# Experts' weights fetched two passes ahead and at mid pass, and the attention's row norm made by GpSimd from the fourth pass on

## What was changed

The raw weights are fetched at step 7 of a pass for the unit two ahead, where they were fetched at step 14 for the unit one ahead, and the weights of unit 1 are fetched before the first pass as well (this fetches something only in `relative`, where n / 8 is 1). The row norm `xn = (x - mean) * rstd` of units 3 and later moves from VectorE at step 8 to GpSimd at step 9, behind the second half of that pass's weight pieces; units 0 to 2 stay on VectorE.

```diff
--- before.py
+++ after.py
@@ -91,6 +91,7 @@
 
 
 SCORES_LAG = 7
+DVE_NORMS = 3
 WEIGHT_PIECES = 4
 
 TICK = (
@@ -107,9 +108,10 @@
     (4, "out", -3, 0),
     (5, "read_out", -3, 0),
     (6, "pv", -2, 2),
+    (7, "weights_in", 2, 0),
     (8, "pv", -2, 3),
-    (8, "norm", 3, 0),
     (9, "weights", 0, 1),
+    (9, "norm", 3, 0),
     (10, "qk", 2, 0),
     (10, "ot", -2, 0),
     (12, "read_qk", 2, 0),
@@ -118,7 +120,6 @@
     (13, "pv", -1, 0),
     (14, "v", 2, 0),
     (14, "read_v", 2, 0),
-    (14, "weights_in", 1, 0),
     (15, "split", 0, 0),
     (15, "stat", 4, 0),
 )
@@ -222,6 +223,7 @@
     add("warm", 1, WARM_LOADS)
     for kind in ("load", "weights_in", "fload"):
         add(kind, 0)
+    add("weights_in", 1)
     for t in range(n + 3):
         for h in range(H):
             m = H * (t - 1) + h - SCORES_LAG
@@ -519,6 +521,15 @@
                         elif piece % 2:
                             pool.wait_ge(s_split, j)
                         experts.split(pool, raw[e % 2], one, e, piece).then_inc(s_split, 1)
+                elif kind == "norm" and v >= DVE_NORMS:
+                    xt = x_all[:, 2 * (v % B):2 * (v % B) + 2, :]
+                    pool.wait_ge(s_newton, NEWTON_STEPS * stats(v))
+                    pool.wait_ge(s_xnT_mm, v)
+                    for c in range(HALVES):
+                        j = HALVES * (v % B) + c
+                        ins = pool.tensor_scalar(xn[:, c, :], xt[:, c, :], mv[:, j, 0:1], rstd[:, j:j + 1],
+                                                 ALU.subtract, ALU.mult)
+                    ins.then_inc(s_norm, 1)
                 elif kind == "root":
                     lo, m = stat_tiles(v)
                     pool.wait_ge(s_stat, stats(v))
@@ -652,7 +663,7 @@
                     for c in range(lo, lo + m):
                         ins = dve.bn_aggr(mv[:, c, :], bn[:, c, :])
                     ins.then_inc(s_stat, 1)
-                elif kind == "norm":
+                elif kind == "norm" and v < DVE_NORMS:
                     dve.wait_ge(s_newton, NEWTON_STEPS * stats(v))
                     dve.wait_ge(s_stat, stats(v))
                     if v >= 1:
```

## The program it belongs to

```python
x = x + shared_key_attention(LN(x))              # 16 heads, one key and value head
x = x + cross_attention(LN(x), ctx)              # 16 heads, biases
x = x + top2_of_8_experts(LN(x))                 # 128 -> 512 -> 128
x = x + across_attention_and_dynamic_conv(LN(x)) # over the 8 sequences
x = x + relative_attention(LN(x), ctx)           # 16 heads, relative bias
x = x + nearest_of_8_experts(LN(x))              # gated, 128 -> 2*256 -> 128
```

## Baseline

| what | before |
|---|---|
| time, median of 3 runs | 823.32 us (819.88 to 826.23) |
| the profiled execution: its own time, its span | 825.6 us, 823.9 us |
| busy: TensorE matmuls, VectorE, ScalarE, GpSimd | 661.7, 573.3, 402.6, 419.0 us |
| mean granted TensorE clock | 0.885 |

### One profiled run, no edit

One profiled execution on the slowest core, in us unless ns is written; L12 is line 12 of the kernel. 1 busy time (PEld: TensorE's weight loads), 2 busy tenths in 40 slices (PEclk: granted clock), 3 DMA queues, 4 the chain that ended last, 5 costly groups with the idle time before them and its releaser, 6 DMA issues. The chain is left out here.

```text
span 823.9 us, 16400 instructions
## 1 busy us (share of the span) xinstructions
PE 661.7 (80%) x5609; PEld 423.0 (51%) x5622; DVE 573.3 (70%) x1258; ACT 402.6 (49%) x870; POOL 419.0 (51%) x522
## 2 busy tenths in 40 slices
PE   7799989889989886999940857667799989787962
PEld 5345444344444475888840526666444444366751
DVE  5779889789877446545436779895589988635653
ACT  2258778678767402555520440101148877435430
POOL 5524435535540236777744439832545542344774
PEclk9869999999989887999985997879969999778996
DMA  7443435544450020111132000001565550010114
GB/s 181 125 114 96 116 88 122 132 110 114 111 141 3 1 53 18 56 53 53 53 106 53 24 1 0 1 1 38 136 169 138 140 152 24 1 53 21 53 53 125
DMA packets 73302, 62.37 MB, mean 76 GB/s; under 512 B 9766, under 2 KB 65126, under 8 KB 73094
## 3 DMA queue, kind: packets, MB, share of 16 engines
q1 hardware_dynamic: 69254, 53.19, 25.0%
q0 software_dynamic: 3968, 8.13, 3.2%
HBM read 34.69 MB, written 26.18 MB: 74 GB/s over the span
## 5 line engine op out<-in xcount | busy, mean ns | idle before, releaser
L683 DVE TENSOR_REDUCE self_cross_mx<-self_cross_maxP 128x2 f32<-128x512 f32 x256 | 162.9, 685 | 33.9 <-PE self_cross_maxP L716 32.9
L609 ACT ACTIVATE self_cross_prob<-self_cross_scoresP 128x512 f32<-128x512 f32 x256 | 142.9, 597 | 62.0 <-PE self_cross_scoresP L723 59.5
L716 PE MATMUL self_cross_maxP<-stackK,stackQ 54*128 54x256 bf16 x512 | 96.3, 291 | 10.1 <-DVE self_cross_mx L683 8.4
L723 PE MATMUL self_cross_scoresP<-stackQ,stackK 56*128 56x256 bf16 x512 | 92.0, 289 | 12.7 <-DMA stackQ<-self_cross_mparts 9.5
L683 DVE TENSOR_REDUCE relative_mx<-relative_maxP 128x2 f32<-128x512 f32 x128 | 81.8, 685 | 20.3 <-PE relative_maxP L716 19.8
L609 ACT ACTIVATE relative_prob<-relative_scoresP 128x512 f32<-128x512 f32 x128 | 71.5, 597 | 32.3 <-PE relative_scoresP L723 31.6
L830 PE MATMUL self_cross_outP<-self_cross_prob,Vp 128*32 128x256 f32 x1024 | 75.8, 418 | 0.0
L1380 POOL DMA_INDIRECT result_rows<-ffn_y,ffn_put x62 | 61.0, 984 | 21.8 <-issue 14.9
L1375 POOL DMA_INDIRECT ffn_front_xn<-token_rows,ffn_take x62 | 60.1, 969 | 23.5 <-issue 17.7
L1606 DVE TENSOR_TENSOR ffn_hlo<-ffn_hTP,ffn_hhi 128x512 fp32r<-128x512 f32 (+1 forms) x62 | 36.6, 590 | 46.8 <-ACT ffn_hhi L1463 46.8
L716 PEld LDWEIGHTS self_cross_maxP<-stackK,stackQ 54*128 54x128 bf16 x512 | 35.4, 97 | 62.0 <-DVE self_cross_mx L683 36.8
(11 more groups left out here) (356 smaller groups left out, 1574.9 us busy)
## 6 DMA issues: line engine op xcount, KB each, us to landing
stackQ<-part_scratch SPq DMA_DIRECT2D x48, 192.0 KB, 3.3
part_scratch<-self_cross_parts SPq DMA_DIRECT2D x32, 192.0 KB, 2.4
stackK<-part_scratch SPq DMA_DIRECT2D x32, 192.0 KB, 4.9
part_scratch<-self_cross_parts SPq DMA_DIRECT2D x32, 128.0 KB, 2.1
self_cross_raw<-experts SPq DMA_DIRECT2D x8, 512.0 KB, 4.0
ffn_late<-result_rows SPq DMA_DIRECT2D x12, 256.0 KB, 4.0
part_scratch<-relative_parts SPq DMA_DIRECT2D x16, 192.0 KB, 2.4
relative_raw<-experts SPq DMA_DIRECT2D x8, 384.0 KB, 3.8
```

Of the source, the lines that this page charges most:

```text
L609: act.activation(prob[q % 2][:, group_at(k), :, :].rearrange("p b c -> p (b c)"), scoresP[m % SBANKS][:, :, :].rearrange("p b c -> p (b c) ...
L683: dve.tensor_reduce(mx[v % 2][:, :, at:at + 1], maxP[m % MBANKS][:, :, :], AX.X, ALU.max).then_inc(s_max, 1)
L716: return pe.matmul(maxP[m % MBANKS][:, c, :], stackQ[v % STACKS][rows, h % HH, c * P:(c + 1) * P], stackK[v % STACKS][rows, keys_of(v, h), ...
L723: return pe.matmul(scoresP[m % SBANKS][:, c, :], stackK[v % STACKS][rows, keys_of(v, h), c * P:(c + 1) * P], stackQ[v % STACKS][rows, h % ...
```

## On the chip

The kernel after takes 788.0 us (median of 4 runs, 785.9 to 792.0), where the kernel before takes 823.4 in the same 4 runs.

What follows compares the result with a forecast made beforehand. It took VectorE as the fullest engine beside TensorE in the steady passes, neither with much slack. Counting 10 us of waits and 4 us of norm gave 14 us less: 809 us, range 800 to 818.

Steps and rivals of the forecast that it cites:

- the three things that the change takes away: Norm on VectorE, about 17.6 us; VectorE's wait for 1/std, 8.5; scores' wait for maxima behind the fetch, 12.3.
- a sum of waits and the norm alone, 10 + 4 us: Both attention phases: half of 20.8 us of waits plus a quarter of 17.6 us of norm, 14 us less.
- The two kinds of wait: VectorE's for 1/std, 8.5 us, and TensorE's scores' for the rows of maxima, 12.3; together 20.8, half counted.
- The waits' rows: Profile rows used: VectorE waits 8.5 us on 1/std; TensorE's scores wait 9.5 and 2.8 us for maxima.
- GpSimd's wait for raw weights: GpSimd's weight piece, ahead of 1/std, waits 32.1 us over 8 fetches; should all but vanish with weights two passes early.
- 17.6 us of norm: VectorE's norm in 13 of 16 and 5 of 8 units, about 12.0 + 5.6 us, moves; a quarter counted.
- TensorE is nearly as full: Steady passes: TensorE's matmuls 30.15 of 32 and 62.95 of 72 us, VectorE 30.27 and 61.76; so little norm counted.
- The way to a slower kernel: SyncE's list, second phase: step 7's fetch holds q and k stores 4.0 us in 8 passes; about 841 us; slower 0.07.

## Looking back

### Why the prediction was right in its direction and wrong in its size

The main cause: the raw weights' fetch stood in SyncE's queue directly ahead of the rows of maxima that TensorE's scores wait for. Moving that one fetch from step 14 to step 7 of the pass, with nothing else changed, took the kernel from 823.7 to 791.1 us (ratio 0.9623, 0.9577 to 0.9669); the whole change gives 0.9578 (0.9525 to 0.9631), and the whole change with the fetch put back to step 14 gives 0.9939. GpSimd waited for the same fetch, but that is the smaller part: with the fetch two units ahead at step 14 and the norm on VectorE, which spares GpSimd nearly all of that wait, the kernel took 812.9 us against 820.3, and with the fetch then moved to step 7 it took 793.0. The loads of the stacks stood behind the fetch too, but TensorE's waits for them hardly moved (1.5 to 1.0 us in the first phase, 3.0 to 3.6 in the second).

- **Faster, by the fetch.** Right in direction and, in part, in mechanism: the prediction named the three things that the change takes away (the norm's time on VectorE, VectorE's wait for 1/std, the scores' wait behind the fetch), and both waits shrank as said. But it gave 14 us, and 35 came.
- **The step that failed: a sum of waits and the norm alone, 10 + 4 us.** It put at nothing, without a reason, what TensorE's own work gains when its clock no longer falls, though its rows showed a mean granted clock of 0.93 over 72 us of the first phase. From the first to the last pass of the two phases TensorE's idle time fell by 14.6 us (29.0 to 14.4), which is about the 14 of the sum; the busy time of the same matmuls fell by 16.5 (291.2 to 274.7), the larger half of the 31.1. In a traced pass of the kernel before, the granted clock went from 1.00 to 0.74 and 0.50 in the two windows of 2 us after TensorE had stood nearly still (busy for 0.16 of 2 us), and the pass's 158 matmuls were busy for 14.81 us, where another long pass that kept a clock of 1.00 has 13.21: 1.6 us. In the first phase the whole fall of the busy time, 13.8 us, lies in the seven passes that had a mean clock of 0.50 to 0.91 (101.0 us, and 87.3 for the same passes after, of which only the very first is still below 1.00). A row of waits doesn't hold this: it is work that is slower after the wait. All the traces part this way: four with the fetch at step 14 have 27 to 31 us of idle time and 283 to 291 of busy time, four with it at step 7 have 12 to 14 and 273 to 276.
- **"The two kinds of wait [...] fall in the same slow passes and partly cover each other: I count half, 10 us."** This was wrong too, by less. They do fall in the same passes, but one behind the other. In the same traced pass the weights and the rows of maxima land together at 146.3 us; TensorE has stood still for 1.07 us, its scores start there, and only then GpSimd's weight piece, 1/std and the norm follow, so that TensorE stands still a second time, for 1.98 us, until 151.84. One late transfer is paid twice. The pass took 18.13 us, and the same pass after takes 13.29: 2.8 us less idle and 2.0 less busy. Over the two phases TensorE's waits for the rows of maxima fell by 11.3 us, and in the first its waits for VectorE's reductions by 5.5, 16.8 together and not 10. That the sum of 14 lies so near the 14.6 of idle time is in part luck: the waits were put too low, and the 4 us of norm is not shown.
- **The waits' rows were too low as well.** A second delay in the same pass hides part of the first. With GpSimd fed early and the fetch still at step 14 (norm on GpSimd), the scores waited 9.9 us in the first phase and 8.3 in the second, where the rows of before had 9.5 and 2.8: in the second phase something had covered them. VectorE's norm beside GpSimd's late pieces, 1.40 us long in the pass at 621 us, is the likely cover: with GpSimd fed early and the norm on VectorE (0.34 us a half in the median), the scores waited 5.6 us there. No run isolates it.
- **GpSimd's wait for raw weights, 4.0 us a fetch, should all but vanish.** It did, 32.1 to 0.0 us in the first phase, but it was not worth much by itself. With the fetch two units ahead at its old place and the norm on VectorE, the kernel took 812.9 us (ratio 0.9911), 7 us less than the kernel before. The lead was not needed either: one unit ahead at step 7 gives 791.1 us, and the full fetch change without the norm's move 793.0, in a series where the kernel before took 820.3 (0.9647, 0.958 to 0.9714).
- **"Of the 17.6 us of norm I count a quarter, 4 us."** With the fetch in its new place the norm on VectorE or on GpSimd gives 791.1 and 787.7 us in the same series, and the intervals overlap: 0 to about 4 us, not settled. Part of its price before was itself the fetch's: in the first phase its two halves took 1.4 to 1.65 us in five passes where GpSimd was late and 0.6 where they met no weight piece. In the pass told above, the first half began at 149.54 us and took 1.39, while GpSimd's weight piece ran from 149.58 to 150.84; the second half took 0.33. The Trainium skill ("SBUF — State Buffer", Who interferes with whom) says that a VectorE `tensor_scalar` in a two-port mode and GpSimd contend for a pair of ports, which one of them holds for a whole instruction while the other blocks; the trace agrees in that the first half ended only behind the piece, and no run shows in which mode it ran or which of the two was first. Moved to GpSimd with the fetch left late, the norm gave 11 us (0.9866, 0.9785 to 0.9947), since a late 1/std then holds up nothing on VectorE. What the norm's move is worth depends on where the fetch is.
- **"TensorE is nearly as full" as the reason to discount.** It was read from windows that held slow and fast passes together, 62.95 of 72 us at a clock of 0.93. The fast passes alone are the measure of what is left when the slow ones go: 13.3 us against 16.0 to 18.3, six times in the first phase, 23.9 us together.
- **The way to a slower kernel** (the fetch at step 7 holds SyncE's list until GpSimd has split the same pass's weights, and the stores of q and k behind it) didn't come. GpSimd, no longer waiting, has split them before the list gets there: in the second phase the last piece ended at 591.6 us and the fetch was issued at 592.98, right behind the loads of the stacks, with 5.1 us to spare before the next store.

How the 14.6 us of idle time part into queue and norm chain can't be told more finely than this, and no run keeps the clock up with the fetch left late: which passes drop in clock differs between the traces. Outside the two phases the span is 3.8 us longer ahead of the first cut, 5.8 shorter between the phases and 0.7 shorter behind them, and TensorE is busy for 3.5 us more there; this is not explained, and the first cut alone lies anywhere from 35.5 to 42.8 us in the traces.

### What to carry to other kernels

Look at what stands behind a large transfer in a queue, not only at who waits for it: a small transfer that something needs soon should be issued ahead of it, or the large one moved to where nothing urgent follows. Where passes alternate between long and short, take the gain from the difference of the two kinds of pass (here 24 us from six passes), and not from shares of the rows of waits: waits that start from one late transfer can come one behind another, and the work after a wait can be slower, so count the busy time of long and short passes as well as the idle time.

### What the runs showed of the hardware

- A small transfer behind a large one pays for the large one. The rows of maxima (two transfers of 8 KB), issued 0.48 us behind a 512 KB fetch, were there 3.6 us later (142.74 to 146.32); with the fetch moved away, the scores' waits for them fell from 9.5 to 0.3 us in the first phase. The Trainium skill ("DMA: Bandwidth & Descriptors", Queues, rings and completion order) says that each DMA engine takes a ring's descriptors in order, and that both transfers of an issuing engine share a row of rings; the trace agrees, since the small transfers were there only when the large one was.
- A stall of about 2 us of TensorE (busy 0.16 of 2 us) was followed by a granted clock of 0.74 and then 0.50 in the next windows of 2 us; TensorE was busy for 14.81 us in that pass. Another long pass kept a clock of 1.00 (109.68 to 126.29, 16.61 us, busy 13.21), with stalls of 1.68 and 1.45 us, so the fall doesn't come with every long pass.
- The norm of 128 x 128 float32 (one of the two tiles) takes 0.34 us on VectorE undisturbed, 1.39 for the tile that a GpSimd weight piece of 1.26 us ran beside (149.54 us), and 0.80 on GpSimd.
